# Causal attention with keys on the partitions, four query tiles at a time

**Profile.** How to read it: one execution, slowest core, us unless ns; L and a number is a source line. 1 busy time by engine, 2 the same in 40 slices (tenths; PEclk the granted TensorE clock), 3 DMA queues, 4 the chain that set the end, 5 groups by cost and what they waited for, 6 DMA issues and landing times.

```text
span 1221.7 us, 18925 instructions; the slowest of 8 cores (1213.2 to 1221.7 us)
## 1 busy us (share of the span) xinstructions
PE 1183.0 (97%) x6304; PEld 570.1 (47%) x6304; DVE 479.8 (39%) x730; ACT 340.8 (28%) x498; POOL 95.6 (8%) x172
## 2 busy tenths in 40 slices
PE   4899999999999999899999999999999999999997
PEld 2444444444444444444444454444454454444443
DVE  5553333344432213222212334443444444444445
ACT  3422222222222111121213232323332333333331
POOL 2221211111110001100100000000000000000000
PEclk9899999999999999899999999999999999999999
DMA  8779998659433844853435554122024034344531
GB/s 285 223 211 188 188 218 215 120 118 239 110 78 70 146 87 114 265 164 120 142 118 127 90 162 139 51 94 73 9 79 136 12 87 139 77 139 149 162 121 69
DMA packets 64461, 163.01 MB, mean 133 GB/s; under 512 B 7280, under 2 KB 7280, under 8 KB 62832
## 3 DMA queue, kind: packets, MB, share of 16 engines
q1 hardware_dynamic: 58752, 138.73, 39.5%
q0 software_dynamic: 5616, 23.07, 12.1%
HBM read 134.51 MB, written 50.33 MB: 151 GB/s over the span
## 4 chain that ended last, share of the span: by engine, by line
PE 92%; DMA 4%; SPq 1%; ACT 1%; issue 1%; DVE 1%; POOL 0%; DVEq 0%; ACTq 0%; POOLq 0%
PE ps L1051 19%; PE ps L1024 19%; PE ps L928 13%; PE ps L935 13%; PE ps L975 12%; PE ps L1075 5%; PE ps L961 5%; PE pst L1035 2%; PE ps L946 2%; PE pst L910 2%; DMA wgi<-wgu 2%; DMA wqk_b<-wqk 1%; DMA xst<-xo 1%; PE pst L1063 1%; ACT xnq L814 0%
## 5 line engine op out<-in xcount | busy, mean ns | idle before, releaser
L1051 PE MATMUL ps<-xbuf,pT 128*128 128x512 bf16 x1088 | 246.6, 379 | 1.3 <-DVE oacc L744 1.3
L1024 PE MATMUL ps<-kbuf,qt 128*128 128x512 bf16 x1088 | 246.4, 379 | 0.0
L928 PE MATMUL ps<-xnq,wgu_b 128*128 128x512 bf16 x768 | 184.7, 384 | 4.4 <-ACT wgu_b L794 3.0
L935 PE MATMUL ps<-xnq,wgu_b 128*128 128x512 bf16 x768 | 182.4, 380 | 0.0
L975 PE MATMUL ps<-wd_b,hact 128*128 128x512 bf16 x768 | 170.6, 383 | 1.2 <-DVE hact L679 1.2
L1024 PEld LDWEIGHTS ps<-kbuf,qt 128*128 128x128 bf16 x1088 | 106.0, 98 | 126.4
L877 ACT ACTIVATE pT<-pst 128x1024 bf16<-128x1024 bf16 (+1 forms) x72 | 70.3, 977 | 326.4 <-PE pst L1035 326.4
L1051 PEld LDWEIGHTS ps<-xbuf,pT 128*128 128x128 bf16 x1088 | 103.4, 98 | 112.8 <-issue 1.4
L679 DVE TENSOR_TENSOR hact<-silu,ps 128x512 bf16<-128x512 bf16 x96 | 65.9, 687 | 216.0 <-PE ps L935 214.4
L702 DVE TENSOR_REDUCE mx<-ps 128x1 f32<-128x1024 f32 (+1 forms) x72 | 83.9, 1165 | 110.9 <-PE ps L1024 109.2
L831 ACT ACTIVATE silu<-ps 128x512 bf16<-128x512 f32 x96 | 57.3, 597 | 221.4 <-PE ps L928 221.4
(11 more groups left out here) (50 smaller groups left out, 653.5 us busy)
## 6 DMA issues: line engine op xcount, KB each, us to landing
xst<-xo SPq DMA_DIRECT2D x48, 512.0 KB, 6.6
kbuf<-kT_s SPq DMA_DIRECT2D x64, 256.0 KB, 4.5
xbuf<-xn_s SPq DMA_DIRECT2D x64, 256.0 KB, 4.3
xn_s<-xnr SPq DMA_DIRECT2D x48, 256.0 KB, 6.4
kT_s<-kst SPq DMA_DIRECT2D x48, 256.0 KB, 5.3
wgu_b<-wgu POOLq DMA_DIRECT2D x20, 512.0 KB, 11.2
xst<-xq SPq DMA_DIRECT2D x16, 512.0 KB, 15.4
xres<-xq SPq DMA_DIRECT2D x16, 512.0 KB, 4.9
```

The lines of the kernel that those rows point to most:

```text
L928: ins = t.matmul(ps[:, lo:lo + 512], wgu[:, hb % WG, 0, c, :], xnq[:, 4 * qb:4 * qb + 4, c, :], start=(c == 0), stop=(c == DC - 1))
L935: ins = t.matmul(ps[:, lo + 512:lo + 1024], wgu[:, hb % WG, 1, c, :], xnq[:, 4 * qb:4 * qb + 4, c, :], start=(c == 0), stop=(c == DC - 1))
L1024: ins = t.matmul(sc[:, 512 * i:512 * (i + 1)], qt[grp][:, tile % 4, c, :], kbuf[slot][:, :, c, :], start=(c == 0), stop=(c == DC - 1))
L1051: ins = t.matmul(ps[:, 2048 + hf * 512:2048 + (hf + 1) * 512], pT[:, n % 2, 4 * i + jj, :], xbuf[slot][:, jj, hf * 512:(hf + 1) * 512], st ...
```

**Timings so far.**

| | before |
|---|---|
| median of three runs | 1223.4 us (1222.6 to 1225.87) |
| the profiled execution, its time | 1223.24 us |
| its span on the slowest core | 1221.7 us (cores: 1213.2 to 1221.7) |
| TensorE busy | 1183.0 us, 97% |
| VectorE busy | 479.8 us, 39% |
| ScalarE busy | 340.8 us, 28% |
| GpSimd busy | 95.6 us, 8% |
| chain that ended last, TensorE's share | 92% |
| moved by DMA | 163.01 MB |

**Task.**

```python
xn = _layernorm(x, axis=-1)
# attention: q, k, v = xn @ Wq, xn @ Wk, xn @ Wv
scores = jnp.where(causal, -jnp.inf, q @ k.T)
weights = jax.nn.softmax(scores / jnp.sqrt(1024), axis=-1)
s = weights @ v
# feed-forward, hidden width 3072, weights times 1/127
h = jax.nn.silu(xn @ wg.T) * (xn @ wu.T)
g = _silu(h @ wd.T)
x = x + s * g
```

**Modification.** A unit is now a group of four query tiles against two key blocks, 20 units in place of 72, ordered by group, so that the key blocks are loaded again for each group. The scores are made transposed: 128 keys on the partitions, the group's up to 512 queries along the columns, eight chunks a unit. ScalarE copies each chunk to SBUF in FP32. VectorE takes the maximum over the eight chunks, element by element; TensorE transposes that result (one 128x128 transpose a tile), VectorE reduces it to one maximum a query, and multiplies the identity by it; a matmul of ones with these diagonals spreads the maxima over all partitions. VectorE subtracts them from each chunk, ScalarE takes exponentials, and these are the stationary operand for the values as they stand: the transposes of the weights are gone. GpSimd adds the weights of the chunks, and a matmul with a column of ones turns their sums into one number a query. The result of a tile is written to the buffer of its residual, which serves every second tile.

```diff
-UNITS = [(sb, t) for sb in range(6) for t in tiles_of(sb)]
-UNITS += [(6, 12), (6, 13), (6, 15), (7, 15), (6, 14), (7, 14)]
+UNITS = [(g, u) for g in range(4) for u in range(2 * g + 2)]
...
+def blocks_of(n):
+    return 2 * UNITS[n][1], 2 * UNITS[n][1] + 1
...
+def tiles_of(n):
+    g, u = UNITS[n]
+    return [t for t in range(4 * g, 4 * g + 4) if t >= 2 * u]
...
+def chunks_of(n):
+    g = UNITS[n][0]
+    return [(b, jj, 128 * max(0, b - 4 * g)) for b in blocks_of(n) for jj in range(4)]
...
+    def rows(n, after):
+        for k, t in enumerate(tiles_of(n)):
+            order.append(("av", n, t))
+            order.extend(after.get(k, ()))
+    scores(0, {})
+    scores(1, {2: [("mt", 0)], 5: [("mb", 0)]})
+    scores(2, {2: [("mt", 1)], 5: [("mb", 1)]})
+    rows(0, {1: [("mt", 2)], 2: [("mb", 2)]})
+    rows(1, {0: [("yt", 0), ("ls", 0)], 1: [("yt", 1), ("ls", 1)]})
+    for n in range(3, NU):
+        ended = {3: (0, 1), 4: (2, 3)}.get(n, ends_of(n - 2) if n > 4 else ())
+        after = {}
+        if n > 3 and ended:
+            after = {2: [("yt", ended[0]), ("ls", ended[0])], 5: [("yt", ended[1]), ("ls", ended[1])]}
+        scores(n, after)
+        order += [("vo", t) for t in ended]
+        rows(n - 1, {0: [("mt", n)], 1: [("mb", n)]})
+    a, b = ends_of(NU - 2)
+    c, d = ends_of(NU - 1)
+    order += [("yt", a), ("ls", a), ("av", NU - 1, c), ("yt", b), ("ls", b), ("av", NU - 1, d),
+              ("vo", a), ("yt", c), ("ls", c), ("vo", b), ("yt", d), ("ls", d), ("vo", c), ("vo", d)]
...
+    for n in range(3, NU):
+        ended = {3: (0, 1), 4: (2, 3)}.get(n, ends_of(n - 2) if n > 4 else ())
+        sums_of = ended if n > 3 else ()
+        order += several("mx", n, 0, 4) + [("li", t) for t in sums_of[:1]]
+        order += several("mx", n, 4, 7) + [("li", t) for t in sums_of[1:]]
+        order += several("mx", n, 7, 8) + [("fi", t) for t in ended]
+        sums = [("ac", n - 1, t) for t in tiles_of(n - 1)]
+        order += [sums[0], ("rd", n), sums[1]]
+        if not is_first(n):
+            order.append(("db", n))
+        order += several("sb", n, 0, 4) + sums[2:3] + several("sb", n, 4, 8) + sums[3:4]
...
+    for n in range(3, NU):
+        ended = {4: (2, 3)}.get(n, ends_of(n - 2) if n > 4 else ())
+        order += several("ev", n, 0, 3) + [("ye", t) for t in ended[:1]]
+        order += several("ev", n, 3, 6) + [("ye", t) for t in ended[1:]] + several("ev", n, 6, 8)
+        if is_first(n):
+            order.append(("ms", n))
+        else:
+            order += [("al", n), ("ms", n), ("ab", n)]
+        order += several("ex", n, 0, 8)
...
+BANK_RING = [w for w in ATT if w[0] in ("s", "mt", "mb", "yt", "ls")]
+ROWS_RING = [w for w in ATT if w[0] in ("av", "vo")]
...
+            def load_keys(n, k):
+                b, place = blocks_of(n)[k], 2 * (n % 2) + k
+                if n >= 4:
+                    s.wait_ge(s_qk, 8 * (n - 1))
                 columns_stored(s, b)
+                for jj in range(4):
+                    s.dma_start(out=kbuf[place][:, jj, :, :].rearrange("p c q -> p (c q)"),
+                                in_=kT_s[b][:, jj, :]).then_inc(s_kl[place], 16)
...
+            def load_residual(t):
+                if t >= 2:
+                    s.wait_ge(s_out[t % 2], 16 * (t // 2))
+                s.dma_start(out=xres[:, t % 2, :], in_=xq_h[t]).then_inc(s_rl[t % 2], 16)
+                s.dma_start(out=gres[:, t % 2, :], in_=g_s[t]).then_inc(s_rl[t % 2], 16)
+
+            def store_out(t):
+                s.wait_ge(s_ad, t + 1)
+                s.dma_start(out=out_h[t * 128:(t + 1) * 128, :],
+                            in_=xres[:, t % 2, :]).then_inc(s_out[t % 2], 16)
...
+            def sum_weights(n):
+                place, first = UNITS[n][0] % 2, is_first(n)
+                done = n_sum(n)
+                if not first:
+                    cs = chunks_of(n)[0][2]
+                    g.wait_ge(s_ab, n_old(n) + 1)
+                    g.wait_ge(s_lp, done)
+                    g.tensor_tensor(lsum[:, place, cs:512], lsum[:, place, cs:512],
+                                    albc[:, cs:512], ALU.mult).then_inc(s_lp, 1)
+                    done += 1
+                elif n >= 6:
+                    g.wait_ge(s_li, 4 * (UNITS[n][0] - 1))
+                for i, (b, jj, cs) in enumerate(chunks_of(n)):
+                    if first and i == 0:
+                        continue
+                    g.wait_ge(s_ex, 8 * n + i + 1)
+                    if first and i == 1:
+                        g.tensor_tensor(lsum[:, place, :], pT[:, n % 2, 0, :],
+                                        pT[:, n % 2, 1, :], ALU.add).then_inc(s_lp, 1)
+                    else:
+                        g.wait_ge(s_lp, done)
+                        g.tensor_tensor(lsum[:, place, cs:512], lsum[:, place, cs:512],
+                                        pT[:, n % 2, i, cs:512], ALU.add).then_inc(s_lp, 1)
+                    done += 1
...
+            def maximum(n, i):
+                b, jj, cs = chunks_of(n)[i]
+                cs0 = chunks_of(n)[0][2]
+                g = UNITS[n][0]
+                src = sbf[:, n % 2, i, :]
+                v.wait_ge(s_se, 8 * n + i + 1)
+                if b >= 4 * g:
+                    if n == 0 and i == 0:
                         v.wait_ge(s_mask, 16)
+                    v.tensor_tensor(src[:, cs:cs + 128], src[:, cs:cs + 128],
+                                    maskb[:, jj * 128:(jj + 1) * 128], ALU.add).then_inc(s_mk, 1)
+                    v.wait_ge(s_mk, n_mask(n) + i + 1)
+                if i == 0:
+                    return
+                done = n_max(n) + i - 1
+                if i == 1:
+                    v.tensor_tensor(mrow[:, cs:512], sbf[:, n % 2, 0, cs:512], src[:, cs:512],
+                                    ALU.max).then_inc(s_mm, 1)
+                elif i < 7:
+                    v.wait_ge(s_mm, done)
+                    v.tensor_tensor(mrow[:, cs:512], mrow[:, cs:512], src[:, cs:512],
+                                    ALU.max).then_inc(s_mm, 1)
+                else:
+                    v.wait_ge(s_mm, done)
+                    if n >= 1:
+                        v.wait_ge(s_mt, n)
+                    v.tensor_tensor(mrow_b[:, cs:512], mrow[:, cs:512], src[:, cs:512],
+                                    ALU.max).then_inc(s_mm, 1)
+                    if cs > cs0:
+                        v.tensor_copy(mrow_b[:, cs0:cs], mrow[:, cs0:cs]).then_inc(s_mm, 1)
+            def maximum_by_tile(n):
+                tiles = tiles_of(n)
+                nt = len(tiles)
+                lo = tiles[0] % 4
+                src = bank_b_of(("mt", n), 128 * nt).rearrange("p (t q) -> p t q", q=128)
+                new = mrun[:, n, lo:lo + nt]
+                v.wait_ge(s_mt, n + 1)
+                if is_first(n):
+                    v.reduce_max(new, src, axis=AX.X).then_inc(s_r1, 1)
+                    v.wait_ge(s_r1, n + 1)
+                else:
+                    v.reduce_max(m4[:, n, lo:lo + nt], src, axis=AX.X).then_inc(s_r1, 1)
+                    v.wait_ge(s_r1, n + 1)
+                    v.tensor_tensor(new, m4[:, n, lo:lo + nt], mrun[:, n - 1, lo:lo + nt],
+                                    ALU.max).then_inc(s_r2, 1)
+                    v.wait_ge(s_r2, n_old(n) + 1)
+                    v.tensor_tensor(dm[:, n, lo:lo + nt], mrun[:, n - 1, lo:lo + nt], new,
+                                    ALU.subtract).then_inc(s_dm, 1)
+                if n >= 2:
+                    v.wait_ge(s_mb, n - 1)
+                for k in range(lo, lo + nt):
+                    v.tensor_scalar(out=mdiag[:, n % 2, k, :], in0=ident[:],
+                                    scalar1=mrun[:, n, k:k + 1], scalar2=None,
+                                    op0=ALU.mult).then_inc(s_dg, 1)
+            def change_of_maximum(n):
+                cs = chunks_of(n)[0][2]
+                v.wait_ge(s_ms, n + 1)
+                v.wait_ge(s_lp, n_sum(n))
+                v.tensor_tensor(albc[:, cs:512], mspread[:, (n - 1) % 2, cs:512],
+                                mspread[:, n % 2, cs:512], ALU.subtract).then_inc(s_db, 1)
+            def less_maximum(n, i):
+                cs = chunks_of(n)[i][2]
+                v.wait_ge(s_ms, n + 1)
+                v.tensor_tensor(sbf[:, n % 2, i, cs:512], sbf[:, n % 2, i, cs:512],
+                                mspread[:, n % 2, cs:512], ALU.subtract).then_inc(s_sb, 1)
...
+            def empty_scores(n, i):
+                cs = chunks_of(n)[i][2]
+                a.wait_ge(s_qk, 8 * n + i + 1)
                 if n >= 2:
+                    a.wait_ge(s_ex, 8 * (n - 2) + i + 1)
+                a.activation(out=sbf[:, n % 2, i, cs:512], in_=bank_of(("s", n, i), 512)[:, cs:512],
+                             func=AF.Copy).then_inc(s_se, 1)
+            def empty_maxima(n):
+                cs = chunks_of(n)[0][2]
+                a.wait_ge(s_mb, n + 1)
```

(288 more changed lines are left out.)

366 lines of the change are left out of this document (91 added, 275 removed).

**Forecast.** TensorE was taken to bound the kernel: 1223.4 us less 17.5 of net work, plus 6 (diagonals), 4 (start) and 10 (tail), about 1226; with more loss in units with diagonals, 1230 us, range 1210 to 1256.

**Effect.** New time over old: 1.0413, so slower.

| | before | after |
|---|---|---|
| median | 1223.83 us (four runs) | 1274.56 us (four runs, 1273.17 to 1278.15) |
| span of the profiled execution | 1221.7 us | 1272.3 us |
| TensorE busy in it | 1183.0 us | 1184.4 us |
| VectorE busy | 479.8 us | 670.0 us |
| GpSimd busy | 95.6 us | 303.3 us |

The kernel became slower: ratio 1.0413, 95% interval 1.0401 to 1.0426, so about 51 us. Executions in which the cores of one die ran at a lower clock than the others are left out of all times here.

A forecast was written before the change was run, and what follows sets the result against it.

The forecast's parts named there:

- VectorE fits: Full attention unit: VectorE needs some 20 us by its durations, under the 29 us of TensorE, so it does not bind.
- the sums bind only above 3 us each: GpSimd's nine sums of weights a unit: harmless below 3 us each; one was estimated at 1.1 us.
- new waits of TensorE: Waits the longer chain from scores to weights puts in front of TensorE: 14 us in all.
- the diagonals of the maxima: Between transposing maxima and spreading them, VectorE needs about 4 us against 3.45: 0.4 us lost in some 16 units, 6 us.
- the start: Second unit's keys load only after the last down-projection, and exponentials stand before the next evictions on ScalarE: 4 us.
- the units on the causal diagonal: Some more loss in the units with diagonals, raising the forecast from about 1226 to 1230 us.
- TensorE's work: TensorE in the attention: removed weight transposes less added transposes, spreads and row sums, net 17.5 us less.
- the tail: After TensorE's last matmul: last residual waits for a store two tiles before; about 14 us for 4.0, so 10 more.
- 30.5 us of transposes: TensorE work removed: 544 transposes of the weights, eight taking 0.45 us, so 30.5 us go.
- transposes of maxima: TensorE work added: 72 transposes at 0.056 us each, 4 us.
- spreads: TensorE work added: 20 matmuls spreading the maxima over partitions, 0.22 us per 512 columns, 4 us.
- sums by row: TensorE work added: 16 FP32 sums by row, no profile row for them, guessed at 5 us.

**Why the prediction was wrong.**

1230 us were forecast, 1210 to 1256; 1274.6 us lies above the range. The direction was right, but the forecast was 0.5% from no change and gave "slower" a chance of 0.50, so little is owed to it.

**The main cause.** GpSimd's sums of the weights, in the same microseconds, held up VectorE's operations that read two tensors from SBUF. A 512-column subtraction of the maxima took 1.22 us, and with the sums cut to 16 columns 0.69 us; that cut alone brought the kernel from 1274.6 to 1235.3 us, 39 of the some 51 us lost. With the sums whole and the subtraction's second input read from PSUM it took 0.68 us and the kernel 1254.4 us, so about 20 us go with the subtraction's second input. The maxima over the chunks and the masks, which met the sums too (829 for 692 ns, 421 for 289 ns), and the shorter ring of banks of that last run are left for the other 19 us; their shares were not tested by themselves. The Trainium skill's GPSIMD Engine Reference (section 1, Specifications) says that GpSimd's SBUF interfaces are shared with VectorE and contend with its instructions of two SBUF inputs; the traces agree with this, by these numbers and by VectorE's accumulation with one SBUF input, 1275 ns with the sums and without.

**The step that failed** was the price of the new chain. The forecast took VectorE's and GpSimd's durations with the other engine at rest, found that VectorE fits (some 20 us a full unit against 29 us of TensorE) and that the sums bind only above 3 us each, and put new waits of TensorE at 14 us: 6 for the diagonals of the maxima, 4 at the start, 4 in the units on the causal diagonal. By the traces the waits grew by 41.4 us, and with the sums cut by 13.4 us. VectorE did fit a full unit, with about 22.9 us of 28.7 (17.2 with the sums cut), and a 512-column sum took 1.39 us, below the 3 us. The sums acted through VectorE's slower operations, and through ScalarE, whose next evictions stand behind the exponentials that wait for the subtractions. The other part was a term that the sum did not have, TensorE's clock. Term by term, the sum gave 6.5 us more and the profiled spans show 50.6: the waits were put 27 us too small, TensorE's work 19 us too small, the tail 2.5 us too large.

**Where it came to the surface.** Full units hid nearly all of it, with waits of about 0.2 to 0.7 us each, some 3.5 us in all. Where a group's last units, with few tiles left, stand next to a full unit, there is little TensorE work to cover that unit's chain: there single waits reached 5.8 us and came to about 34 us in all, where the forecast had 4 us. With the sums cut the longest of them fell from 5.8 to 2.0 us and all of them to about 10. The order on ScalarE has a part in it: with three evictions moved ahead of the last exponentials the kernel took 1264.5 us, and the wait for VectorE's maxima grew.

**The transposes and the clock.** That 30.5 us of transposes would go was right by count and duration, and the announced work came in: about 4 us of transposes of maxima, 4 us of spreads, and 2.7 us for 16 sums by row, which took 0.17 us each and not the guessed 0.3. But TensorE's busy time in the attention went from 563.2 to 564.9 us, where 17.5 us less was forecast. The forecast had no term for the clock. Up to its last matmul TensorE spent about 37 us of the attention at the lower of its clock's two levels (a granted clock of 0.50, 1.2 for 2.4 GHz), in seven stretches that began during a wait or right behind one, and was busy for about 31 us of them; in the kernel before there was no such stretch. That costs an estimated 15 us, half of the busy time: eight matmuls took 3.22 us behind a wait of 5.8 us, and 1.89 us ahead of it. With the sums cut the lower level was there for 10 us and the busy time was 553.2 us, so that most of the saving shows. Some 4 us of the difference between forecast and measured work are not accounted for.

**The small terms.** The wait for the spread diagonals, forecast at 6 us in all, was 1.2 us, once, at the start. The start was forecast at 4 us and took about 7 (waits of 2.0, 1.2, 3.3 and 0.5 us, the 1.2 among them), the same with the sums cut but for the last. The tail was right in its mechanism and a little high, 7.5 us more for 10, as the chain of the changed kernel shows (start, length, what):

```profile
1256.11 5.30 DMA out<-xres
...
1261.86 4.66 DMA gres<-g_s
...
1268.08 1.22 DVE xres L903
```

The last matmul ends at 1260.8 us; store, load and VectorE's two passes follow one another in one buffer, and most of the store ran under the last matmuls.

**What is left.** With the sums cut the kernel still took about 11 us more than the kernel before (1235.3 for 1224.1). By the windows of the two profiled executions, whose spans lie 12.9 us apart, TensorE's busy time is 10.1 us less, its waits 13.4 us more, and the tail 9.6 us longer. What of these waits is order and what is bare length was not taken apart.

**What to carry to other kernels.**

Work moved to an idle engine is priced with its neighbours at work: ask first which of their operations it slows when both run, and what waits for those. Here an operation with one of its two inputs in PSUM kept its time beside GpSimd, and one with both in SBUF took nearly twice as long. And taking matmul work away only pays if the stream stays closed: the same change that removed about 20 us of it net opened waits, and the clock, lower behind them, took back an estimated 15.

**What the runs showed of the hardware.**

- A 512-column FP32 subtraction on VectorE took 1.22 us beside GpSimd's sums and 0.69 us without; in that company a sum took 1.39 us, and 1.21 us where the subtraction had one input in PSUM.
- A 128-column mask took 289 ns without sums, 421 ns in the changed kernel, and 617 ns where the sums met it most.
- DMA at 170 GB/s did not slow the subtraction: with the sums cut it took 0.69 us, as long as the subtraction of two maxima in the changed kernel that met no sum. The Trainium skill's SBUF — State Buffer (section SBUF: two separate sides) says that engine and DMA ports are separate and do not contend; the trace is in line with it.
- In the changed kernel TensorE's granted clock was lower (0.66, 0.67) where waits had been, with DMA at work (0.82) and without (0.00); 10 us windows with TensorE's busy time, its clock, the DMA share and GB/s:

```profile
901.00:911.00 10.00, 10.00 (x51) 1.00 0.63 210
...
1031.00:1041.00 10.00, 4.21 (x17) 0.66 0.82 286
...
1221.00:1231.00 10.00, 6.63 (x21) 0.67 0.00 0
```
